# A two-layer graph network with layer norms on one core: where the iota lies, when products and counts run, and the order of the end

**Profiler page.** The page is one execution under the profiler, slowest core; times in us unless marked ns, Lnnn a source line. Parts: engine busy times, 40 slices in busy tenths (PEclk is TensorE's granted clock), DMA queues, the critical chain, the costliest instruction groups (busy, mean ns, idle before and its releaser), DMA issues.

```text
span 584.5 us, 14427 instructions
## 1 busy us (share of the span) xinstructions
PE 492.3 (84%) x4288; PEld 395.4 (68%) x4288; DVE 407.1 (70%) x1712; ACT 327.8 (56%) x814; POOL 409.6 (70%) x423
## 2 busy tenths in 40 slices
PE   1299999998998888787877998898998988988991
PEld 0167677776776676566755876685777876867891
DVE  4697767768778867577776677767667777676353
ACT  1276666647656656455655565555555656564325
POOL 6777777777777777777777777777777777776000
PEclk9999999999567885598987888986987997899996
DMA  7623332333323332232333333232332333332003
GB/s 240 160 76 93 77 87 77 87 79 87 93 75 84 82 87 70 78 92 70 88 82 84 81 86 79 76 86 72 79 90 74 85 81 79 86 79 60 1 20 93
DMA packets 74337, 49.05 MB, mean 84 GB/s; under 512 B 53464, under 2 KB 67214, under 8 KB 74126
## 3 DMA queue, kind: packets, MB, share of 16 engines
q0 software_dynamic: 13312, 27.29, 16.6%
q1 hardware_dynamic: 60941, 20.77, 14.4%
HBM read 36.18 MB, written 1.60 MB: 65 GB/s over the span
## 4 chain that ended last, share of the span: by engine, by line
POOL 46%; PE 23%; issue 17%; DVE 8%; DMA 2%; ACT 1%; SPq 1%; DVEq 0%; ACTq 0%
POOL work L776 43%; PE ps L832 6%; PE ps L810 6%; PE ps L847 4%; POOL AT L776 3%; DVE work L909 2%; PE ps L567 1%; DMA work<-in_x,idx 1%; PE ps L822 1%; PE ps L636 1%; PE ps L587 1%; DMA bases<-in_first 1%; DVE work L941 1%; DVE work L899 1%; ACT work L1125 1%
## 5 line engine op out<-in xcount | busy, mean ns | idle before, releaser
L776 POOL DMA_INDIRECT work<-in_x,idx x336 | 329.7, 981 | 103.6 <-issue 101.5
L965 ACT CAST AT<-ps 128x350 f32 x416 | 197.0, 474 | 101.2 <-PE ps L850 63.6
L847 PE MATMUL ps<-work 128*128 128x350 f16 x416 | 141.2, 381 | 18.8 <-ACT AT L965 10.8
L909 DVE TENSOR_SCALAR work<-work 128x350 f16<-128x350 f16 x416 | 109.4, 319 | 22.4 <-PE ps L847 22.0
L832 PE MATMUL ps<-work 128*128 128x39 f32 x672 | 111.3, 323 | 7.2 <-issue 7.1
L832 PEld LDWEIGHTS ps<-work 128*128 128x128 f32 x672 | 104.0, 236 | 16.8 <-issue 11.2
L810 PE MATMUL ps<-AT 128*128 128x128 bf16 (+1 forms) x1575 | 111.5, 232 | 0.0
L941 DVE TENSOR_TENSOR work<-ps,work 128x512 f32<-128x512 f32 x84 | 57.9, 689 | 72.4 <-DMA work<-in_x,idx 72.1
L810 PEld LDWEIGHTS ps<-AT 128*128 128x128 f16 (+1 forms) x1575 | 103.2, 106 | 0.5
L847 PEld LDWEIGHTS ps<-work 128*128 128x128 f16 x416 | 55.9, 134 | 60.9 <-ACT AT L965 33.5
L776 POOL DMA_INDIRECT AT<-in_x,idx x80 | 78.9, 986 | 24.4 <-issue 23.8
(11 more groups left out here) (118 smaller groups left out, 463.8 us busy)
## 6 DMA issues: line engine op xcount, KB each, us to landing
work<-work SPq DMA_DIRECT2D x312, 32.0 KB
work<-in_x,idx POOLq DMA_INDIRECT x336
work<-in_efT SPq DMA_DIRECT2D x52, 64.0 KB
hT<-in_xT SPq DMA_DIRECT2D x1, 1600.0 KB, 11.3
xb<-in_x SPq DMA_DIRECT2D x25, 64.0 KB, 2.3
out<-work SPq DMA_DIRECT2D x6, 256.0 KB
AT<-in_x,idx POOLq DMA_INDIRECT x80
AT<-in_rows SPq DMA_DIRECT2D x1, 512.0 KB, 4.0
```

Source lines behind the costliest of these rows:

```text
L776: pool.indirect_dma_start(gathered_tile(u, j), None, x, bass.IndirectOffsetOnAxis(idx[:, t:t + 1], 0))\
L847: nc.tensor.matmul(psA[j % 2], own[j], mv[:, j, :], start=True, stop=False, skip_group_check=True).then_inc(mv_used, 1)
L909: nc.vector.tensor_scalar(mv[:, j, :], iota[:, 0:CCOLS], m_key[:, t:t + 1], None, ALU.is_equal).then_inc(mv_done, 1)
L965: nc.scalar.copy(AT[:, :, bass.ds(base[j], CWIN)], psA[j % 2].rearrange("p (a w) -> p a w", w=CWIN)).then_inc(copied, 1)
```

**Old kernel.**

| | before |
|---|---|
| median of 3 runs | 589.87 us (586.03 to 590.04) |
| profiled execution, its own time | 586.26 us |
| its span in the profile | 584.5 us |
| TensorE busy | 492.3 us (84%) |
| VectorE busy | 407.1 us (70%) |
| ScalarE busy | 327.8 us (56%) |
| GpSimd busy | 409.6 us (70%) |
| mean granted TensorE clock | 0.869 |

**Reference program.**

```python
# 3125 nodes x 128 features, 53125 edges sorted by dst, 16 features for each edge
def _L0_gnn_ref(node_feat, edge_feat, src, dst, ...):
    e = (edge_feat @ We1 + be1) @ We2 + be2
    msg = jax.nn.relu(e + node_feat[src])
    pooled = jax.ops.segment_sum(msg, dst, num_segments=node_feat.shape[0])
    h = (1.0 + eps) * node_feat + pooled
    h = jax.nn.relu(_bn(h @ Wm1 + bm1, g1, b1, m1, v1)) @ Wm2 + bm2
    return _bn(h, g2, b2, m2, v2)

def _L1_gnn_ref(shape_features, W1, b1, W2, b2, edge_src, edge_dst):
    out1 = jnp.einsum('nd,od->no', shape_features, W1) + b1
    aggr = jax.ops.segment_sum(shape_features[edge_src], edge_dst, ...)
    return out1 + jnp.einsum('nd,od->no', aggr, W2) + b2

x = _layernorm(x + _L0_gnn_ref(x, edge_attr_16, src, dst, ...), axis=-1)
x = _layernorm(x + _L1_gnn_ref(x, ..., src, dst), axis=-1)
```

**Patch.** The iota that the one-hots are compared with is copied to PSUM once (bank 7), and the block steps, which had banks 6 and 7, share one bank. The buffer `mv` of the 350-column one-hots is doubled. In every fourth group from 8 to 84 the counts of two groups are done, so that the last twenty groups have none. The room for products in a group is 18 matmuls up to group 49, then 24 where two groups are counted and 42 elsewhere (it was 36 everywhere); sums may start with 8 pairs instead of 12 and a little earlier, and the pairs of chunks 5 and 6 are held for the groups after the counts have ended, where they accumulate in their own banks. Groups with few products repeat the feature matmuls (`AGAIN`), as often as it takes to come to about 16 further matmuls, 48 in group 2. The last group is added, rectified and summed tile by tile, its last gather takes only the 5 rows that exist, and the end is written in a fixed order with the chunks as 5, 0, 1, 2, 3, 4, 6. The scratch for the descriptors of the indirect DMAs is set to 8192 bytes.

```diff
 FILL = 36
-LEAST = 12
+LEAST = 8
+LATER = 4
+
+
+def room_of(u):
+
+    return FILL // 2 if u < 50 else 2 * FILL // 3 if COUNTED[u] else FILL + 6
+
+
+
+EXTRA_FROM, EXTRA_EACH, EXTRAS = 8, 4, 20
+
+
+def counted_in():
+
+    found, at = [], 0
+    for u in range(GROUPS):
+        n = 2 if u >= EXTRA_FROM and (u - EXTRA_FROM) % EXTRA_EACH == 0 and u < EXTRA_FROM + EXTRAS * EXTRA_EACH else 1
+        found.append(list(range(at, min(at + n, GROUPS))))
+        at = min(at + n, GROUPS)
+    return found
+
+
+COUNTED = counted_in()
+COUNT_SLOT = {v: u for u, vs in enumerate(COUNTED) for v in vs}
+HOLD_FROM = COUNT_SLOT[GROUPS - 1] + 1
+HOLD_FROM = COUNT_SLOT[GROUPS - 1] + 1
+HELD = (5, 6)
...
-        room = FILL
-        while room >= PARTS:
+        room = room_of(u)
+        held = sorted(((d, b) for d, b in left if d // ZONES in HELD and u >= HOLD_FROM
+                       and NODE_SLOT[b] + READY <= u), key=lambda p: p[::-1])[:room // PARTS]
+        fill[u] += [(None, pair) for pair in held]
+        left -= set(held)
+        room -= PARTS * len(held)
+        while room >= PARTS and u < GROUPS - 1:
             if not todo:
-                if len(sums) >= 2 and u < sums[-2].end_slot + 2:
-                    break
-                there = {c: sorted((d, b) for d, b in left if d in zones(c)
-                                   and max(NODE_SLOT[d], NODE_SLOT[b]) + READY <= u) for c in range(CHUNKS)}
+                there = {c: sorted((d, b) for d, b in left if d in zones(c) and c not in HELD
+                                   and NODE_SLOT[b] + READY <= u and NODE_SLOT[d] + READY <= u + 1 + LATER
+                                   and COUNT_SLOT[last_group(d)] < u) for c in range(CHUNKS)}
                 c = max(there, key=lambda c: len(there[c]))
-                if len(there[c]) < LEAST:
+                if len(there[c]) < LEAST or len(sums) >= 2 and u < sums[-2].evict_slot + 1:
                     break
                 now, todo = Sum(len(sums), c, there[c]), list(there[c])
                 sums.append(now)
...
+FEWEST, WAKE = 16, 48
+AGAIN = [max(0, (WAKE if u == 2 else FEWEST) - PARTS * len(FILLERS[u]) + GROUP - 1) // GROUP if 2 <= u < GROUPS - 1 else 0
+         for u in range(GROUPS)]
...
-        mv = edge.take(GROUP * CCOLS // 2, F16).rearrange("p (j c) -> p j c", j=GROUP)
+        mv = edge.take(GROUP * CCOLS, F16).rearrange("p (g j c) -> p g j c", g=2, j=GROUP)
...
+        iota_ps = bank(7)[:, 0:CCOLS // 2].bitcast(F16)
+
+        def node_bank(q):
+
+            b = bank(6) if q < BLOCKS - 1 else bank(0)
+            return b[:, 0:2 * D], b[:, 2 * D:3 * D], b[:, 3 * D:4 * D]
...
         def gather(pool, u):
...
+                n = min(P, EDGES - t * P)
+                pool.indirect_dma_start(gathered_tile(u, j)[0:n, :], None, x,
+                                        bass.IndirectOffsetOnAxis(idx[0:n, t:t + 1], 0))\
+                    .then_inc(gathered[u % RING] if u < GROUPS - 1 else end_rows[j], 16)
...
-            def features(u):
+            def features(u, times=1):
...
-                for j in range(GROUP):
+                for j in list(range(GROUP)) * times:
...
+                    if v == GROUPS - 1:
+                        pe.wait_ge(end_msg, j + 1)
...
+                    if s is None:
+                        pe.wait_ge(lo_done, b + 1)
+                        add_pairs(pe, [(d, b)])
+                        continue
...
-                counts(u, (0, 1))
+                for v in COUNTED[u][:1]:
+                    counts(v, (0, 1))
                 if u:
                     sums(u - 1)
-                counts(u, (2, 3))
+                for v in COUNTED[u][:1]:
+                    counts(v, (2, 3))
                 node_pe_counts(pe, u)
+                for v in COUNTED[u][1:]:
+                    counts(v, (0, 1))
+                    counts(v, (2, 3))
                 if u + 1 < GROUPS:
-                    features(u + 1)
+                    features(u + 1, 1 + AGAIN[u])
                 fill(u)
                 node_pe_end(pe, u)
...
-                    ins = nc.vector.tensor_scalar(own, iota[:, 0:BLOCK], b_key[:, t:t + 1], None, ALU.is_equal)
+                    ins = nc.vector.tensor_scalar(own, iota_ps[:, 0:BLOCK], b_key[:, t:t + 1], None, ALU.is_equal)
...
-                    if v:
-                        dve.wait_ge(mv_used, t - GROUP + 1)
-                    nc.vector.tensor_scalar(mv[:, j, :], iota[:, 0:CCOLS], m_key[:, t:t + 1],
+                    if v >= 2:
+                        dve.wait_ge(mv_used, t - 2 * GROUP + 1)
+                    nc.vector.tensor_scalar(mv[:, k, j, :], iota_ps[:, 0:CCOLS], m_key[:, t:t + 1],
                                             None, ALU.is_equal).then_inc(mv_done, 1)
 
...
+                    for j in range(GROUP):
+                        dve.wait_ge(end_rows[j], 16)
+                        nc.vector.tensor_tensor(gathered_tile(u, j), psE[:, j * D:(j + 1) * D], gathered_tile(u, j),
+                                                ALU.add).then_inc(end_sum, 1)
...
+                if u + 1 < GROUPS:
+                    for v in COUNTED[u + 1][1:]:
+                        one_hots(v)
...
+        ORDER = [5, 0, 1, 2, 3, 4, 6]
+        HELD_EARLY = (5, 0, 1, 6)
...
         def late_pe(pe):
...
+            rest_of = {c: sorted(((d, b) for d, b in LEFT if d in zones(c) and b < LAST), key=lambda p: p[::-1])
+                       for c in ORDER}
+
+            def some(n, until):
+
+                for c in HELD_EARLY:
+                    while n and rest_of[c] and rest_of[c][0][1] < until:
+                        if rest_of[c][0][1] == LAST - 1:
+                            pe.wait_ge(lo_done, LAST)
+                        add_pairs(pe, [rest_of[c].pop(0)])
+                        n -= 1
+
+            pe.wait_ge(lo_done, LAST - 1)
+            node_y(pe, LAST - 1)
+            pe.wait_ge(added, GROUPS)
+            pe.wait_ge(copied, TILES)
+            node_z(pe, LAST)
+            some(3, LAST - 1)
+            node_y(pe, LAST)
+            some(1, LAST - 1)
+            node_turn(pe, LAST - 1)
+            some(2, LAST - 1)
+            node_out1(pe, LAST - 1)
+            some(3, LAST - 1)
+            node_turn(pe, LAST)
+            some(2, LAST - 1)
+            node_out1(pe, LAST)
+            some(5, LAST)
             pe.wait_ge(lo_done, BLOCKS)
-            for c in range(CHUNKS):
-                if c > 1 and by_chunk[c]:
-                    add_pairs(by_chunk[c])
-                add_pairs([(d, LAST) for d in zones(c)]).then_inc(acc_done, 1)
+            for c in ORDER:
+                add_pairs(pe, rest_of[c] + [(d, LAST) for d in zones(c)]).then_inc(acc_done, 1)
...
+            link(nc.vector.tensor_copy(bank(7)[:, 0:CCOLS // 2], iota_words))
...
-    nc = bacc.Bacc("TRN2", target_bir_lowering=False, num_devices=1)
+    nc = bacc.Bacc("TRN2", target_bir_lowering=False, num_devices=1, dynamic_dma_scratch_size=8192)
...
```

More of the change, by code:

```diff
@@ L79, in end @@
         self.d0, self.d1 = min(d for d, _ in pairs), max(d for d, _ in pairs) + 1
+        if slot is not None:
+            self.evict_slot = min(max(slot + 1, NODE_SLOT[self.d1 - 1] + READY), GROUPS)
         assert sorted({d for d, _ in pairs}) == list(range(self.d0, self.d1))
 FILL = 36
-LEAST = 12
+LEAST = 8
[14 more added lines that the diff above has]
+HELD = (5, 6)
 def plan():
@@ L132, in homes @@
         for c, b in itertools.product(range(CHUNKS - 1), range(BLOCKS)):
-            if (b, c) in taken or any((d, b) in LEFT for d in zones(c)):
+            if c in HELD or (b, c) in taken or any((d, b) in LEFT for d in zones(c)):
                 continue
@@ L219, in gnn_kernel @@
         c_key = edge.take(TILES // 2, F16)
-        iota = edge.take(CCOLS // 2, F16)
+        iota_words = edge.take(CCOLS // 2)
+        iota = iota_words.bitcast(F16)
         late = Carver(work, WORK)
@@ L356, in gnn_kernel @@
         sum_done = sem("sum_done")
+        end_rows = [sem(f"end_rows{j}") for j in range(GROUP)]
+        end_sum = sem("end_sum")
+        end_msg = sem("end_msg")
         msg_done = sem("msg_done")
@@ L812, in products, with acc, free, add_pairs @@
             return mm
+        def acc(c):
+            return bank(ACC_BANK[c])
+        LAST = BLOCKS - 1
+        opened = set()
+        def free(pe, c):
+            if c < 2:
+                pe.wait_ge(evicted[c], sum(s.bank == c for s in SUMS))
+            elif c == 2:
+                pe.wait_ge(res_done, BLOCKS - 1)
+                pe.wait_ge(rest_done, BLOCKS - 1)
+            elif c == 3:
+                pe.wait_ge(od_done, GROUPS)
+                pe.wait_ge(mv_done, TILES)
+            elif c == 4:
+                pe.wait_ge(res_done, BLOCKS)
+                pe.wait_ge(rest_done, BLOCKS)
+            else:
+                pe.wait_ge(copied, TILES)
+        def add_pairs(pe, pairs):
+            for d, b in pairs:
+                c = d // ZONES
```

(149 more changed lines are left out.)

125 lines of the change are left out of this document (63 added, 62 removed).

**Effect.** Slower: a run takes 8.1% more time than it did.

The changed kernel takes 637.48 us (median of 4 runs, 631.41 to 637.65) against 588.83 us before: a ratio of 1.0808, with a 95% interval of 1.0732 to 1.0885. It is about 49 us slower, where 560 us had been forecast. (The quotient of the two medians is 1.0826, inside the interval.) The profiled execution took 637.42 us, its span is 635.6 us.

What follows compares the result with a forecast made beforehand. GpSimd's gathers were taken to set the pace between 29 and 527 us. Savings of 7 us on gathers, 19 us at the end and some 3 us on transfers and lag made 29 us, from 589.9 to about 560 us, range 548 to 576.

Steps and rivals of the forecast that it cites:

- Counts moved forward: Gather-paced stage, 29 to 527 us: moving counts forward saves nothing by itself, as TensorE, VectorE and ScalarE wait for gathers.
- The gathers should gain 7 of 13 us by the iota in PSUM: GpSimd's 416 gathers: at 0.94 us each, less disturbed by one-hots, they would save about 13 us; 7 us counted.
- The end should get 19 us shorter: After the last gather: last groups without counts and most products already run, so 35 us instead of 54.
- A further 3 us: Smaller last transfers and less lag were to bring some 3 us.
- The strongest way to a slower kernel: Early groups: repeats fail to raise TensorE's clock, add 2.3 us each, about 600 us; slower by over 1% had chance 0.05.

**Why the prediction was wrong.**

The prediction was 560 us and the measured time is 637.48 us (ratio 1.0808, 1.0732 to 1.0885). The main cause is the doubled groups: every fourth group from 8 to 84 does the counts of two groups, so that the last twenty have none. With no doubled group and the rest of the change kept, but for one more block with its parts in a tile of its own and more products left for the end, the kernel took 580.22 us, a ratio of 0.9847. Between the sums of group 8 and group 84 the changed kernel takes 444.2 us and the one without doubled groups 364.6 us: 79.6 us for 20 doubled groups, 4.0 us each on average (6.0 us each up to the sum of group 28). They give back 27.8 us at the end (122.3 against 150.1 us from sum 84 on).

**Counts moved forward were put at no cost, "as TensorE, VectorE and ScalarE wait for gathers there".** This is the step that failed. It took the waiting of the engines as room that can be filled anywhere. For VectorE there was room on average: before, it was busy for 43.46 of 60 us in the window from 60 to 120 us. For TensorE there was hardly any, as it was busy for 57.03 us of that same window. But each engine works its queue in order, and the second count stands in the middle of a loop: VectorE's one-hots in front of the sum, ScalarE's last copies behind the ReLU that waits for the sum, TensorE's second count behind these copies, the next features and the block step behind that, and VectorE's next sum behind the block step. In one of the costliest doubled groups the sums came 9.5 and 9.6 us apart, where four gathers take 5.0 us, and TensorE stood for 3.75 us of it. The gathers may run only eight groups ahead, and four later; once that lead is used up, GpSimd waits, 81.3 us in all against 1.2 us before, nearly all of it in front of the gathers that need the buffers of a doubled group, and what is lost to the gathers is not made up. Two runs show it from two sides. With only the order altered, the one-hots behind the sum and the copies ahead of the ReLU, the time fell to 603.33 us (ratio 1.0335). With five doubled groups instead of twenty, the 56 groups without doubling, which had the same products and repeats, fell from 324.8 to 271.0 us, and the whole to a ratio of 1.0186. How the part that reordering leaves divides between TensorE's second count, the products behind it and the clock was not measured.

**The gathers should gain 7 of 13 us by the iota in PSUM.** The mechanism was right and the size too low: a gather went from 981 to 951 ns, 13.0 us over all, and with none doubled the gathers ended 14.4 us earlier than before. The Trainium skill says in "SBUF — State Buffer", section "Who interferes with whom", that a VectorE instruction with at most one input in SBUF and outside the two-port modes does not contend with GpSimd, and that the two-port modes do. The traces agree with that rule: the groups of gathers have means of 947 to 952 ns with the iota in PSUM in every run, and of 974 to 995 ns with it in SBUF.

**The price of the iota in PSUM was left out.** The 350-column one-hots went from 319 to 388 ns on average. Where a doubled group has two sets of them in the loop, this counts: with the iota back in SBUF and all else changed, the kernel took 615.66 us (ratio 1.0415), some 15 to 23 us less, as its four runs spread from 605.05 to 621.55 us. With five doubled groups the same edit was worth nothing (1.024 against 1.0186). So it is a second cause only together with the doubled groups. The Trainium skill, "VectorE: DVE Perf Modes", section "The perf-mode tier table", gives `tensor_scalar` of 2048 elements up to four times the basic rate on 16-bit data in SBUF and at most twice with an operand in PSUM. The direction agrees with the trace, which shows a factor of 1.2 on a whole instruction of 350 columns, though none on one of 128 columns (271 and 273 ns).

**The end should get 19 us shorter, from 54 to 35 us after the last gather.** The 54 us were read wrongly. The chain of waits left GpSimd at 527 us, and that gather was taken as the last; the timeline has the last one ending at 538.4 us. From there on the end was 46.1 us and became 34.2 us, so the gain is 11.9 us. The time after came out almost as forecast; the time before was misread. A further 3 us were counted for smaller last transfers and less lag; no run tells them apart.

**The strongest way to a slower kernel: the repeated features do not raise TensorE's clock, and the time is 600 us.** They did raise it, in part: the first matmul of 350 columns that took 0.31 us came at 42.1 us with the repeats, at 120.7 us without them, and from 60 to 120 us these matmuls took 415 ns on average against 475 ns. But the repeats took 11.7 us more of TensorE in that window (17.7 against 6.0 us of feature matmuls), and taking them out changed the ratio only from 1.0808 to 1.0728, with overlapping intervals. So the kernel became slower although the condition of this way did not hold, and by another way than the one named.

**What to carry to other kernels.**

Idle time of an engine is room for more work only at the place where the engine waits; work put elsewhere in an in-order queue moves everything behind it, so before moving work ask which instruction of the loop between the engines comes next on that queue. A burst of double work in every fourth step costs more than its average says when the lead of the prefetch is short. And when the chain of waits leaves an engine, that is not the last thing the engine did: take the last instruction from the timeline. Where durations have two levels, look at the shortest and the mean beside the median, which can stay where it is while a third of them get faster.

**What the runs showed of the hardware.**

- An indirect DMA of 128 rows costs GpSimd 0.94 us and 0.30 us of issue when undisturbed; one-hots on VectorE from an iota in SBUF lifted the mean to 974 to 995 ns, from an iota in PSUM only to 947 to 952 ns.
- After TensorE had stood for 3.75 us, 24 products of 128 columns took 115 ns each, at a granted clock of 0.50; two groups earlier, in the same kernel, 24 took 64 ns each at 1.00. In the kernel with the other order the pause was 1.41 us: the first counts behind it still took 0.31 us each (granted clock 0.99), and the 24 products 2.3 us later 115 ns each (0.50).
- Early in the run the profile's granted clock can read 1.00 while matmuls are slow: without repeats it was 1.00 from 60 to 120 us, and none of 48 matmuls of 350 columns took less than 448 ns; with repeats it was 0.67, and their mean was 415 ns, the shortest 308 ns. In both kernels it reads 1.00 up to 40 us as well. So there the durations, and not the granted clock, tell how fast matmuls ran.
